# A third output buffer, another order on ScalarE, and a last step of its own in a two-network graph kernel

**Profiler page.** The page is one execution under the profiler, slowest core; times in us unless marked ns, Lnnn a source line. Parts: engine busy times, 40 slices in busy tenths (PEclk is TensorE's granted clock), DMA queues, the critical chain, the costliest instruction groups (busy, mean ns, idle before and its releaser), DMA issues.

```text
span 1736.9 us, 33339 instructions
## 1 busy us (share of the span) xinstructions
PE 1714.8 (99%) x10090; PEld 1624.6 (94%) x10090; DVE 1427.1 (82%) x3911; ACT 998.7 (58%) x2124; POOL 734.1 (42%) x927
## 2 busy tenths in 40 slices
PE   9999999999999999999999999999999999999996
PEld 8999999999999999999989989899888889898895
DVE  7888888888888888888877878878788787887867
ACT  5555555566555655556655565565655646556553
POOL 4655566655566555668621402213032230312203
PEclk9999999999999999999999999999999999999998
DMA  5211111111111101121220212202022020120201
GB/s 205 62 42 30 60 51 57 42 43 47 51 57 59 44 30 60 51 94 47 96 64 22 71 46 61 69 21 84 31 61 73 27 82 27 58 72 27 64 19 55
DMA packets 82301, 98.37 MB, mean 57 GB/s; under 512 B 5200, under 2 KB 80592, under 8 KB 82256
## 3 DMA queue, kind: packets, MB, share of 16 engines
q1 hardware_dynamic: 81392, 96.43, 17.8%
q10 hardware_dynamic: 864, 1.44, 0.2%
HBM read 72.69 MB, written 25.17 MB: 56 GB/s over the span
## 4 chain that ended last, share of the span: by engine, by line
PE 90%; DVE 4%; issue 2%; ACT 2%; POOL 1%; DMA 0%; ACTq 0%; SPq 0%; DVEq 0%; POOLq 0%
PE n_ps_w L71 11%; PE n_ps_w L81 11%; PE n_ps_w L76 11%; PE n_ps_wh L71 7%; PE n_ps_wh L76 7%; PE n_ps_wh L81 7%; PE n_ps_ctx L81 4%; PE n_ps_ctx L76 4%; PE n_ps_ctx L71 4%; PE n_ps_lin L71 3%; PE n_ps_lin L76 3%; PE n_ps_lin L81 3%; PE n_ps_u L1135 3%; PE n_ps_u L392 3%; PE n_ps_u L1137 2%; PE n_ps_u L1136 2%
## 5 line engine op out<-in xcount | busy, mean ns | idle before, releaser
L598 POOL TENSOR_TENSOR n_proj_lo<-n_proj,n_proj_hi 128x384 fp32r<-128x384 f32 x256 | 262.8, 1029 | 59.5 <-ACT n_proj_hi L516 59.2
L71 PE MATMUL n_ps_w<-n_w_hi,hT_pair 128*128 128x384 f32 x1152 | 271.0, 343 | 0.3 <-DVE n_w_lo L835 0.3
L81 PE MATMUL n_ps_w<-n_w_lo,hT_pair 128*128 128x384 f32 x1152 | 262.2, 335 | 0.0
L76 PE MATMUL n_ps_w<-n_w_hi,hT_pair 128*128 128x384 f32 x1152 | 262.1, 335 | 0.0
L516 ACT ACTIVATE n_proj_hi<-n_proj 128x384 fp32r<-128x384 f32 x256 | 132.9, 519 | 163.3 <-DVE n_proj L778 162.2
L1365 POOL TENSOR_TENSOR n_c_sigma<-n_c_var,n_half 128x2 f32<-128x2 f32 x64 | 44.8, 700 | 392.7 <-DVE n_c_var L1474 392.6
L778 DVE TENSOR_TENSOR n_proj<-n_ps_w,row 128x384 f32<-128x384 f32 x256 | 142.0, 555 | 81.6 <-PE n_ps_w L81 75.7
L1258 ACT ACTIVATE n_wh_hi<-n_ps_wh 128x512 fp32r<-128x512 f32 x192 | 112.4, 586 | 165.9 <-PE n_ps_u L1137 126.9
L76 PEld LDWEIGHTS n_ps_w<-n_w_hi,hT_pair 128*128 128x128 f32 x1152 | 205.7, 188 | 0.0
L81 PEld LDWEIGHTS n_ps_w<-n_w_lo,hT_pair 128*128 128x128 f32 x1152 | 205.6, 188 | 0.0
L71 PEld LDWEIGHTS n_ps_w<-n_w_hi,hT_pair 128*128 128x128 f32 x1152 | 194.5, 189 | 0.5 <-issue 0.5
(11 more groups left out here) (185 smaller groups left out, 4782.3 us busy)
## 6 DMA issues: line engine op xcount, KB each, us to landing
x_res<-x SPq DMA_DIRECT2D x64, 384.0 KB, 3.6
x_in<-x SPq DMA_DIRECT2D x63, 384.0 KB, 3.2
x<-x_out SPq DMA_DIRECT2D x32, 384.0 KB, 2.8
out<-x_out SPq DMA_DIRECT2D x31, 384.0 KB, 2.8
adj_in<-adj SPq DMA_DIRECT2D x64, 128.0 KB, 2.2
n_w_raw<-weights SPq DMA_DIRECT2D x8, 576.0 KB, 5.8
adjT<-adj_t SPq DMA_DIRECT2D x32, 128.0 KB, 2.1
w_raw<-weights SPq DMA_DIRECT2D x3, 576.0 KB, 12.0
```

Source lines behind the costliest of these rows:

```text
L71: pe.matmul(out, a_hi, b_hi, start=(i == 0), stop=False)
L76: pe.matmul(out, a_lo, b_hi, start=False, stop=False)
L81: last = pe.matmul(out, a_hi, b_lo, start=False, stop=(i == len(pairs) - 1))
L598: pool.tensor_tensor(proj_lo[:, b, m], proj[:, b, m], proj_hi[:, b, m].bitcast(F32), ALU.subtract).then_inc(proj_lo_ready, 1)
```

**Starting point.**

| what | us |
|---|---|
| time, median of 3 runs (1738.58 to 1738.7) | 1738.62 |
| the profiled execution | 1738.63 |
| its span | 1736.9 |
| PE busy | 1714.8 (99%) |
| DVE busy | 1427.1 (82%) |
| ACT busy | 998.7 (58%) |
| POOL busy | 734.1 (42%) |

**Reference program.**

```python
for l in range(2):
    m_left  = einsum('bsh,oh->bso', h, W_left[l])
    m_right = einsum('bsh,oh->bso', h, W_right[l])
    u_left  = einsum('bih,bjh->bij', h, m_left) / temper
    u_right = einsum('bih,bjh->bij', h, m_right) / temper
    u = u_left * adj_tri + u_left * diag_mask + u_right * swapaxes(adj_tri, 1, 2)
    delta = exp(u) * adj
    attention = delta / (sum(delta, axis=2, keepdims=True) + 1e-10)
    ctx = attention @ (h @ W_lin[l].T + b_lin[l])
    h = relu((ctx - mean(ctx)) / (std(ctx, ddof=1) + 1e-3) * ln_a[l] + ln_b[l])
x = x + h
```

**Modification.**

- Network one, first step: VectorE makes the fourth weight's low half after `attn_low` instead of before it.
- Network two has a third output buffer, for the fourth group of each flight.
- SyncE sets the initial counts of four semaphores that TensorE set; TensorE sets one of the two that it keeps after its first transposes.
- In pairs 2 and 3 ScalarE takes the sixth high half of the factors ahead of the context's normalisation instead of behind it.
- The last pair of the last flight has its own order on all engines: scores of turn 7 ahead of the linear products of turn 7, which go to the two banks of `ps_wh`; GpSimd takes the last sigma ahead of group 6's scale and shift; group 4's and 5's residuals come earlier on VectorE; group 7 is finished ahead of group 6's residual, and is stored ahead of it.

```diff
@@ network one, VectorE, step @@
-                if first:
-                    weights_low(3)
                 if k in (2, 3):
                     x_shift_of(it, k)
                 attn_low(it, k)
+                if first:
+                    weights_low(3)
@@ network two, buffers @@
+        last_rstd = sb("last_rstd", [P, G])
+        outs = [x_out[0], x_out[1], x_out[0], sb("x_out2", [P, G, D])]
+        out_turn = [0, 1, 0, 2]
...
+        def stored_until(it, q):
+
+            return loads_of(it, q) if q % 2 == 0 else 16 * it + 16
@@ SyncE: stores, start and end @@
-                sp.dma_start(group(out_g, i, q), x_out[q % 2][:]).then_inc(out_stored[q % 2], 16)
+                sp.dma_start(group(out_g, i, q), outs[q][:]).then_inc(out_stored[out_turn[q]], 16)
...
+            sp.sem_inc(wh_hi_ready, 2)
+            sp.sem_inc(wh_lo_ready, 2)
+            sp.sem_inc(lin_out, 1)
+            sp.sem_inc(oT_psum, 1)
             for q in range(FLIGHT):
                 load_adjT(0, q)
...
-            for q in range(FLIGHT - 1):
+            for q in range(2):
                 store_out(iters - 1, q)
-                if q < 2:
-                    load_res(iters - 1, q + 2)
+                load_res(iters - 1, q + 2)
             for b in range(G):
                 sp.wait_ge(final_sum, b + 1)
-                sp.dma_start(out_g[out_g.shape[0] - 1][:, b, :], x_out[1][:, b, :]).then_inc(out_stored[1], 16)
...
+                sp.dma_start(out_g[out_g.shape[0] - 1][:, b, :], outs[3][:, b, :]).then_inc(out_stored[2], 16)
+            store_out(iters - 1, 2)
@@ TensorE: last step and start @@
+            def last_step(it, j):
+
+                linear(it, j, 1)
+                scores(it, j + 1)
+                for b in range(G):
+                    context(it, j, b)
+                for b in range(G):
+                    linear(it, j + 1, b, own=ps_wh[:, b, 0:D])
+                for b in range(G):
+                    context(it, j + 1, b)
...
             pe.wait_ge(first.hT_lo_ready, after(ones - 1, 3, 1, 2))
-            pe.sem_inc(hT_hi_ready, 1)
             pe.sem_inc(hT_lo_ready, 1)
-            pe.sem_inc(wh_hi_ready, 2)
-            pe.sem_inc(wh_lo_ready, 2)
-            pe.sem_inc(lin_out, 1)
-            pe.sem_inc(oT_psum, 1)
             pe.wait_ge(first.o_ready, after(ones - 1, 5, 1, 1))
             transpose_o(0, 1)
+            pe.sem_inc(hT_hi_ready, 1)
@@ ScalarE: last step, and the order in step @@
+            def last_step(it, j):
+                exponential(it, j)
+                exp_high(it, j)
+                linear_high(it, j, 1)
+                exponential(it, j + 1)
+                divide(it, j, 0)
+                exp_high(it, j + 1)
+                divide(it, j, 1)
+                for b in range(G):
+                    linear_high(it, j + 1, b)
+                for b in range(G):
+                    divide(it, j + 1, b)
+                c_normalise(it, j)
...
                 if ends and not last_two:
-                    factor_high(it, pair + 1, 4)
-                if not last:
+
+                    for u in (4, 5):
+                        factor_high(it, pair + 1, u)
                     c_normalise(it, j + 1)
-                if not last and (last_two or not ends):
-                    factor_high(it, pair + 1, 4)
-                if not last:
-                    factor_high(it, pair + 1, 5)
+                else:
+                    c_normalise(it, j + 1)
+                    for u in (4, 5):
+                        factor_high(it, pair + 1, u)
@@ GpSimd: last step @@
                 sigma(it, j)
+                if final and pair == 3:
+
+                    sigma(it, j + 1)
+                    res_scale(it, j)
+                    res_shift(it, j)
+                    return
@@ VectorE: last two steps @@
                     factor_low(it, pair + 1, 3)
                     context_shift(it, j + 1)
-                    if not last_two:
+                    if last_two:
+                        residual(it, 4)
+                    else:
                         hT_low(it, j + 4)
...
+            def last_step(it, j):
+                residual(it, 5, (0,))
+                linear_low(it, j, 0)
+                mask_scores(it, j)
+                add_sides(it, j)
+                residual(it, 5, (1,))
+                mask_exp(it, j)
+                linear_bias(it, j, 1)
+                exp_low(it, j)
+                linear_low(it, j, 1)
+                mask_scores(it, j + 1)
+                add_sides(it, j + 1)
+                for b in range(G):
+                    inverse_sum(it, j, b)
+                mask_exp(it, j + 1)
+                linear_bias(it, j + 1, 0, ps_wh[:, 0, 0:D])
+                exp_low(it, j + 1)
+                linear_low(it, j + 1, 0)
+                linear_bias(it, j + 1, 1, ps_wh[:, 1, 0:D])
+                context_stats(it, j)
+                linear_low(it, j + 1, 1)
+                context_shift(it, j)
+                for b in range(G):
+                    inverse_sum(it, j + 1, b)
+                context_stats(it, j + 1)
+                finish_last()
+                residual(it, 6)
```

More of the change, by code:

```diff
@@ L954, in network_two @@
         adjT_loaded = [sem(f"adjT_loaded{q}") for q in range(FLIGHT)]
-        out_stored = [sem(f"out_stored{s}") for s in range(STREAMS)]
+        out_stored = [sem(f"out_stored{s}") for s in range(3)]
+        def stored_until(it, q):
+            return loads_of(it, q) if q % 2 == 0 else 16 * it + 16
         half_ready, ones_ready = sem("half_ready"), sem("ones_ready")
@@ L1064, in sync @@
                 sp.sem_inc(out_stored[t], 16)
+            sp.sem_inc(out_stored[2], 16)
             with sp.Fori(0, iters - 2) as it:
@@ L1067, in sync @@
             turn(iters - 2, False)
-            for q in range(FLIGHT - 1):
+            for q in range(2):
                 store_out(iters - 1, q)
-                if q < 2:
-                    load_res(iters - 1, q + 2)
+                load_res(iters - 1, q + 2)
             for b in range(G):
                 sp.wait_ge(final_sum, b + 1)
-                sp.dma_start(out_g[out_g.shape[0] - 1][:, b, :], x_out[1][:, b, :]).then_inc(out_stored[1], 16)
-            for t in range(2):
-                sp.wait_ge(out_stored[t], 16 * (iters * FLIGHT // 2 + 1 + t))
+                sp.dma_start(out_g[out_g.shape[0] - 1][:, b, :], outs[3][:, b, :]).then_inc(out_stored[2], 16)
+            store_out(iters - 1, 2)
+            sp.wait_ge(out_stored[0], 16 * (2 * iters + 1))
+            sp.wait_ge(out_stored[1], 16 * (iters + 1))
+            sp.wait_ge(out_stored[2], 16 * (iters + 2))
         def tensor(pe):
@@ L1113, in first_factor, with linear @@
                 return high_low_pass(pe, out, pairs)
-            def linear(it, j, b):
+            def linear(it, j, b, own=None):
                 q, layer = j % FLIGHT, j % TURNS // FLIGHT
-                pe.wait_ge(lin_out, after_turn(it, j, G, b + 1))
+                if own is None:
+                    pe.wait_ge(lin_out, after_turn(it, j, G, b + 1))
+                out = ps_lin[:, 0:D] if own is None else own
                 pairs = [(hT_hi[q][:, kt, b], hT_lo[q][:, kt, b],
                           w_hi[layer][:, 2, kt, :], w_lo[layer][:, 2, kt, :]) for kt in range(KT)]
-                high_pass(pe, ps_lin[:, 0:D], pairs)
-                low_passes(pe, ps_lin[:, 0:D], pairs).then_inc(lin_psum, 1)
+                high_pass(pe, out, pairs)
+                low_passes(pe, out, pairs).then_inc(lin_psum, 1)
             def scores(it, j, opening=False):
@@ L1148, in context, with step @@
                 high_low_pass(pe, ps_ctx[:, b, 0:D + 2], pairs).then_inc(ctx_psum, 1)
-            def step(it, pair, final=False):
-                last, last_two = final and pair == 3, final and pair >= 2
+            def step(it, pair, last_two=False):
                 j = 2 * pair
                 linear(it, j, 1)
-                if not last:
-                    factor(it, pair + 1, 0)
+                factor(it, pair + 1, 0)
                 linear(it, j + 1, 0)
@@ L1160, in step @@
                 linear(it, j + 1, 1)
-                if not last:
-                    factor(it, pair + 1, 1)
-                    factor(it, pair + 1, 2)
+                factor(it, pair + 1, 1)
+                factor(it, pair + 1, 2)
                 for b in range(G):
                     context(it, j + 1, b)
[L1166 to L1174, removed]
-                    if not last_two:
-                        transpose_o(it, j + 5)
-                    linear(it, j + 2, 0)
-                    scores(it, j + 2)
+                ends = pair in (2, 3)
+                if ends and not last_two:
+                    transpose_o(it, j + 4)
+                factor(it, pair + 1, 3)
+                if not ends:
+                    transpose_o(it, j + 4)
+                for u in range(4, UNITS):
+                    factor(it, pair + 1, u)
```

(73 more changed lines are left out.)

**Estimate beforehand.** The prediction took the kernel as bound by TensorE, busy 99.65 of 100 us. From 1738.6 us it took 1.7 (loop), 3.5 (tail) and 0.6 (start and handover), giving 1732.8 us, range 1730.6 to 1735.8.

**Effect.** Change in run time: -0.64%.

The changed kernel takes 1727.47 us (median of 6 runs, 1727.4 to 1727.66) against 1738.6 us before (6 runs, 1738.37 to 1738.86): 11.1 us less, a ratio of 0.9936 with a 95% interval of 0.9923 to 0.9949. The forecast was 1732.8 us with a range that began at 1730.6 us, so the gain came out nearly twice as large as the 5.8 us forecast.

A forecast was written before the change was run, and what follows sets the result against it.

The forecast's parts named there:

- the loop: Second network's loop: with ScalarE's order turned, TensorE's seven waits for the factors' last low half go, 1.7 us gained.
- the tail: Last pair and last group of the last flight: earlier TensorE end and centring, less what is given back, 3.5 us gained.
- the start and handover: Initial counts set by SyncE save 0.3 us at the handover, the weights' low half behind attn_low perhaps 0.3 us at the start.
- the earlier end of TensorE: Tail: scores(7) ahead and last linears in banks of their own start the chain to the low halves sooner, 1.8 us.
- The earlier centring: Last group: third buffer and sigma first let centring follow the variance directly, about 3.4 us sooner relative to TensorE's end.
- what is given back: Tail's end: group 6's residual behind the last group's, two operations of about 0.57 us, and its whole 384 KB store, together 1.7 us.
- The way to the other side: Group 6's chain ends last, gives back all tail but 1 us; loop's wait only moves: about 1737 us, within 0.2%, chance 0.14.

**Why the prediction was wrong.**

The direction came true. But of the four places that were priced, the loop was put at 1.7 us and gave 10.3 us, the tail at 3.5 us and gave 0.8 us, and the start and handover at 0.6 us and gave nothing. The loop is the step that failed. That the time came out only 5.3 us off owes something to luck, as the tail and the start erred the other way.

**The main cause of the gain, two parts of the change that need each other.** The forecast put the loop's gain down to ScalarE's order alone: the sixth high half ahead of the normalisation, so that TensorE's scores no longer wait for its low half. With that order alone in the kernel before, the time was 1739.3 us against 1738.6 us; with the third output buffer alone it was 1738.4 us; with both it was 1730.8 us. The two edits are worth 7.7 us together and nothing singly. With the order alone the scores' stall went, but GpSimd's scale, held 5.1 us by a store from the shared buffer, then ran beside VectorE's chain to the next linear, whose operations took 1.0 to 1.4 us instead of 0.4 to 0.6 us, and TensorE waited 1.1 us there in six flights, 6.6 us in all; in the one flight of that kernel in which the scale came 1.5 us later against TensorE's products there was no such wait, and the flight took 106.1 us instead of 107.2 us. With the buffer alone GpSimd ran early, but the late sixth half still held the scores, and VectorE's residual was hit instead. The forecast gave the third buffer a term in the tail only. GpSimd's 48.5 us of waits for the store in the loop are off TensorE's path, but they set when GpSimd collides with VectorE. With both edits and nothing else the loop gained 7.9 of its 10.3 us.

**The same term read from the wrong row.** The 1.7 us came from the recorded waits of PE, 1.8 us in seven. PE's ends are modelled; the weight loads of the kernel before recorded 8.3 us of waits in the same 790 us of the loop, and the starts of the products show 0.33 and 0.49 us lost in each flight at two scores blocks alone (2.45 and 2.61 us where the others take 2.12 us), 5.7 us in seven flights. Both could be read before the change was made.

**A gain that no part of the change is for.** The change puts a new buffer of 8 bytes ahead of `hT_pair1` and so moves it and all behind it by 32 bytes. With nothing but this shift added to the two edits above, the kernel went from 1730.8 to 1728.6 us; with the small buffer put behind the others in the changed kernel, it went from 1727.5 to 1729.7 us. These 2.2 us lie in the loop and are a fifth of the whole gain. The forecast had no term for it.

**The tail, 3.5 us forecast and 0.8 us measured.** Of its terms, the earlier end of TensorE was put at 1.8 us; from the first linear of the last pair to TensorE's end it took 16.9 us before and 15.5 us after, a gain of 1.4 us. At the head of that step VectorE waited 0.85 us for GpSimd, with a residual put ahead of the scores' mask; that this made the 0.4 us is likely and was not tested. The earlier centring was put at 3.4 us and measured 3.3 us. The term that failed is what is given back: put at 1.7 us, measured 3.8 us. The forecast counted two more operations of 0.57 us and a longer store, and took the finish's own durations as they were. But the new order lets GpSimd's scale and shift of group 6 run beside the finish. With those two left out, the finish's operations fell back to 0.17 to 0.62 us and the kernel ended 2.5 us sooner, at 1725.0 us; what was given back was then 1.2 us.

**Start and handover, 0.6 us forecast.** The last scores ahead of the loop start at 908.57 us before and 908.64 us after. In the changed kernel the wait for the first step's attention low half (0.5 us before) is gone, but there is a new one of 0.4 us at a later product (the waits for `hT_pair` grew from 0.6 us to 1.0 us), and the 0.4 us of issue time ahead of a factor is 0.5 us after.

**The way to the other side** was that group 6's operations, put last, give back most of the tail. That came true for the tail; it did not decide the time, since the loop gave over ten times as much.

The account of the 11.1 us: 7.7 us for the order with the buffer, 2.2 us for the 32 bytes, and about 1.1 us (1728.59 to 1727.47) for the last step, the initial counts and the first step together. These last were not taken apart on the chip.

**What to carry to other kernels.**

Where TensorE looks busy for 99.7% of a loop, compare the starts of its products, or the waits of its weight loads, before pricing a stall: here the weight loads' row held 8.3 us of waits where the matmuls' row held 1.8 us. Ask of every engine that shares something with the critical one when it will run after the change, not only whether it is on the path: an edit can move a collision instead of removing a wait, and two edits that are worth nothing singly can be worth 7.7 us together. And compare buffer addresses when two programs with the same instructions in a loop differ in its time; an allocation of 8 bytes moved this kernel by 2.2 us.

**What the runs showed of the hardware.**

VectorE operations with both inputs in SBUF were held while GpSimd's `tensor_tensor` of 128x384 ran: 128x256 took up to 1.27 us instead of 0.42 us, 128x384 up to 1.37 us instead of 0.56 us, and the 128x384 `scalar_tensor_tensor` 1.35 us instead of 0.55 us. With one input in PSUM they were not (0.56 us for `n_lin<-n_ps_lin`, 0.95 us for the 128x768 one). The Trainium skill has this under "SBUF — State Buffer", Who interferes with whom: VectorE's second SBUF input comes through a read interface that it shares with GpSimd, held for a whole instruction. The traces agree in all these rows. Beside GpSimd's `tensor_tensor` of only 128x2, VectorE's 128x256 one with both inputs in SBUF took the same 0.41 to 0.42 us as alone, in each of 32 cases of the kernel before. A `tensor_scalar` of only 128x2 elements, with one input, took 0.95 us instead of 0.17 us beside GpSimd.

The pace of fp32r matmuls changed with where buffers lie: 512 columns of `hT_pair1` took 233 ns a matmul with the buffer at a multiple of 64 bytes and 229 ns at 32 bytes above one, about 2% less. Since the shift moved other buffers too (the factors' halves, the linear's, the exponential's), and some blocks with them became slower by 0.02 to 0.03 us, it stays open whether the address of `hT_pair1` itself, its place relative to the stationary operand's buffer or another moved buffer does it. The products of `hT_pair`, of which neither operand moved, gained a little too: in the passes with the weights' low half a mean of 229.3 ns a matmul without the pad and 228.1 ns with it.
